# Two cross-attention blocks on Trainium2: the last norm's root moved behind the last MLP's first layer

**Profiler page.** The page is one execution under the profiler, slowest core; times in us unless marked ns, Lnnn a source line. Parts: engine busy times, 40 slices in busy tenths (PEclk is TensorE's granted clock), DMA queues, the critical chain, the costliest instruction groups (busy, mean ns, idle before and its releaser), DMA issues.

```text
span 168.6 us, 3013 instructions; the slowest of 8 cores (164.1 to 168.6 us)
## 1 busy us (share of the span) xinstructions
PE 151.0 (90%) x1122; PEld 115.8 (69%) x1122; DVE 103.4 (61%) x211; ACT 84.2 (50%) x155; POOL 74.2 (44%) x97
## 2 busy tenths in 40 slices
PE   6697886999999996999977989969998999989993
PEld 2354564587788865779867469949986675746992
DVE  0542483328984569899686555557888875315841
ACT  3034234333635161654749169944888668363520
POOL 4305666887848983620460790033998000010000
PEclk9999999999999999999997599999999999999999
DMA  4799999999999749999200000000000000000001
GB/s 78 253 313 334 322 294 338 335 331 327 320 296 270 264 111 313 258 336 299 84 0 0 0 0 0 4 0 0 0 0 2 4 0 4 2 0 0 4 0 62
DMA packets 6642, 23.43 MB, mean 139 GB/s; under 512 B 739, under 2 KB 1763, under 8 KB 5988
## 3 DMA queue, kind: packets, MB, share of 16 engines
q1 hardware_dynamic: 6628, 23.24, 43.8%
HBM read 22.98 MB, written 0.26 MB: 138 GB/s over the span
## 4 chain that ended last, share of the span: by engine, by line
PE 46%; issue 17%; POOL 17%; DVE 6%; DMA 6%; ACT 4%; SPq 2%; POOLq 1%; DVEq 0%
PE ps L457 39%; DMA rowc<-in_bo 6%; POOL w_lo L357 5%; POOL rowc L383 5%; POOL bvw L374 3%; PE ps L569 2%; DVE hT_lo L1142 1%; SPq L299 1%; ACT Kst L989 1%; PE ps L525 1%; PE ps L487 1%; ACT gT L984 1%; PE ps L522 1%; DVE pn L1108 1%; DVE pT_lo L1085 1%
## 5 line engine op out<-in xcount | busy, mean ns | idle before, releaser
L383 POOL TENSOR_TENSOR rowc<-rowc,bvw 128x256 f32<-128x256 f32 x32 | 24.5, 767 | 2.3
L374 POOL TENSOR_TENSOR bvw<-ring,consts 128x1024 f32<-128x1024 f32 x8 | 15.2, 1901 | 7.1 <-DMA ring<-in_wo 6.0
L457 PE MATMUL ps<-ring,ctxT 128*64 128x256 f32 x128 | 15.7, 383 | 1.4 <-DMA ring<-in_wk 1.4
L357 POOL TENSOR_TENSOR w_lo<-ring,w_hi 128x2048 fp32r<-128x2048 f32 x3 | 13.7, 4577 | 5.9 <-ACT w_hi L945 5.7
L349 POOL TENSOR_TENSOR rstd<-vareps,mhalf 128x2 f32<-128x2 f32 x4 | 2.8, 708 | 30.6 <-DVE vareps L1283 20.4
L1255 DVE TENSOR_REDUCE mx<-ps 128x2 f32<-128x640 f32 x16 | 13.0, 823 | 1.8 <-PE ps L457 1.3
L457 PE MATMUL ps<-warm 128*128 128x512 bf16 x42 | 12.9, 456 | 1.3 <-POOL warm L336 1.3
L457 PEld LDWEIGHTS ps<-ring,ctxT 128*64 128x64 f32 x128 | 9.1, 136 | 6.5 <-issue 2.0
L457 PE MATMUL ps<-VW_hi,pT_hi 128*128 128x256 f32 x32 | 10.1, 316 | 1.4 <-DVE pT_lo L1085 1.4
L906 ACT ACTIVATE fold_raw<-ps 128x514 f32<-128x514 f32 x8 | 4.8, 597 | 12.5 <-PE ps L457 12.5
L1026 ACT ACTIVATE plat<-ps 128x512 f32<-128x512 f32 x16 | 8.7, 595 | 4.5 <-PE ps L457 4.5
(11 more groups left out here) (177 smaller groups left out, 421.9 us busy)
## 6 DMA issues: line engine op xcount, KB each, us to landing
ring<-in_wq SPq DMA_DIRECT2D x8, 514.0 KB, 20.0
ring<-in_wk SPq DMA_DIRECT2D x8, 512.0 KB, 19.9
ring<-in_wv SPq DMA_DIRECT2D x8, 512.0 KB, 19.6
ring<-in_wo SPq DMA_DIRECT2D x8, 512.0 KB, 19.1
ring<-in_wmlp SPq DMA_DIRECT2D x4, 1024.0 KB, 12.1
l1w<-in_l1w SPq DMA_DIRECT2D x1, 1024.0 KB, 12.6
rows_bc<-in_rows SPq DMA_DIRECT2D x4, 128.0 KB, 11.8
x_sb<-in_x SPq DMA_DIRECT2D x1, 256.0 KB, 3.8
```

The lines of the kernel that those rows point to most:

```text
L357: nc.gpsimd.tensor_tensor(w_lo[n][:, W_HALF[half]], w_full[n][:, W_HALF[half]], w_hi[n][:, W_HALF[half]].bitcast(F32), ALU.subtract).then_ ...
L374: nc.gpsimd.tensor_tensor(bvw[:], wring(g, "o").rearrange("p (h d) -> p h d", d=D), const("biasv", g * GH, (g + 1) * GH).unsqueeze(2).broa ...
L383: nc.gpsimd.tensor_tensor(rowc[:, g // NG], rowc[:, g // NG], bvw[:, h], ALU.add).then_inc(sem("rowc_done"), 1)
L457: return pe.matmul(o, w, r, start=start, stop=stop, **k)
```

**Starting point.**

- median of three runs: 180.69 us (180.18 to 180.74)
- span of the profiled execution, slowest core (core 5): 168.6 us
- spans of the 8 cores in it: 164.1 to 168.6 us
- mean granted TensorE clock of core 2 (164.1 us), core 5 (168.6 us): 1.000, 0.980
- TensorE busy, products: 151.0 us (90%), x1122
- VectorE, ScalarE, GpSimd busy: 103.4, 84.2, 74.2 us

**Computes.**

```python
def rmsnorm(x, w):
    var = jnp.mean(jnp.square(x), axis=-1, keepdims=True)
    return x * jax.lax.rsqrt(var + EPS) * w
...
attn_out = attn_out @ out_w + out_b + residual
out = rmsnorm(attn_out, postnorm_w)
out = jax.nn.gelu(out @ mlp_w1 + mlp_b1) @ mlp_w2 + mlp_b2
return out + residual
```

**Change tried.** The out-projection's products swap their operands, so that the result stands turned, features on partitions. Its bias and the residual come in through `latTb`, which GpSimd prepares, as it does `xb` for the output. ScalarE and VectorE make the high and low halves straight from PSUM, with the norm's weight as a factor per partition, and the last MLP's first layer works on rows that aren't yet divided by their root mean square. The squares are summed over partitions by products with a column of ones; GpSimd's power follows; two transposes of a broadcast spread the root along the free axis, and ScalarE copies it to `rstd_row`. VectorE multiplies each first-layer chunk by it on the way to SBUF, ScalarE's gelu reads from there, and ScalarE makes the high half of all chunks but the last. All of the first layer's products now stand ahead of the second layer's. The table load for the gelu stands earlier, and the 13 filler products of this MLP are left out.

```diff
@@ constants
+SUMB = 5
+LAST_FC1 = (1, 2, 3, 4, 6, 5, 1, 2)
-WARM_NORM, WARM_TURN = (5, 8), 5
+WARM_NORM, WARM_TURN = (5,), 5
+SPREAD_AT = 3
-ROWS_BC = ("b2_0", "b2_1", "vb", "ob")
+ROWS_BC = ("b2_0", "b2_1", "vb")
...
@@ GpSimd, behind low_weights(1, (0, 1))
+            nc.gpsimd.tensor_tensor(latTb[:], latT[:], const("ob").unsqueeze(2).broadcast_to([P, DC, Q]), ALU.add
+                                    ).then_inc(sem("latTb_done"), 1)
...
+            nc.gpsimd.tensor_tensor(xb[:], lat[:], rows_bc[:, 1, :].unsqueeze(1).broadcast_to([P, QT, D]), ALU.add
+                                    ).then_inc(sem("xb_done"), 1)
             root(3)
@@ TensorE
+            def last_fc1(f, m, passes):
+                if f == 0:
+                    pe.wait_ge(sem("w_lo_done1"), 1)
+                    for w, h in passes:
+                        pe.wait_ge(sem(f"y_{('hi', 'lo')[h]}{m}"), 1)
+                if f == 5:
+                    pe.wait_ge(sem("rstd_row_done"), 1)
+                wait(pe, "scaled_done", f - 5)
+                for w, h in passes:
+                    ins = mm(ps[:, LAST_FC1[f], 0:Q], fc1_w((w_hi, w_lo)[w][1], m, f), (hT_hi, hT_lo)[h][:, m, :],
+                             m == 0 and (w, h) == FC1_PASSES[0], m == 0 and (w, h) == FC1_PASSES[-1])
...
+            def last_fc2(f):
...
+                pe.wait_ge(sem("gTl_done"), FC + f + 1)
...
+            def square_sums():
+                pe.wait_ge(sem("square_done"), DC)
+                for u in range(QT):
+                    for m in range(DC):
+                        ins = mm(ps[:, SUMB, u:u + 1], squares[:, m, u * P:(u + 1) * P], ones[:, 0:1], m == 0, m == DC - 1)
+                ins.then_inc(sem("sums_mm"), 1)
+            def spread_roots():
+                pe.wait_ge(sem("rstd_done"), NORMS)
+                for u in range(QT):
+                    ins = pe.transpose(ps[:, SUMB, Q + u * P:Q + (u + 1) * P], rstd[:, u, :].broadcast_to([P, P]), ident[:])
+                ins.then_inc(sem("roots_mm"), 1)
+            def last_mlp():
+                for m in range(DC):
+                    for f in range(2):
+                        last_fc1(f, m, FC1_PASSES[:2])
+                square_sums()
+                for m in reversed(range(DC)):
+                    for f in range(2):
+                        last_fc1(f, m, FC1_PASSES[2:])
+                for f in range(2, FC):
+                    if f == SPREAD_AT:
+                        spread_roots()
+                    last_fc1(f, 0, FC1_PASSES[:2])
+                    last_fc1(f, 1, FC1_PASSES)
+                    last_fc1(f, 0, FC1_PASSES[2:])
+                for f in range(FC):
+                    last_fc2(f)
...
-                mm(ps[:, YB[u], 0:D], ident[:], xb[:, u, :], True, False)
+                mm(ps[:, YB[m], 0:Q], ident[:], latTb[:, m, :], True, False)
...
-                    ins = mm(ps[:, YB[u], 0:D], aT[:, c, u * P:(u + 1) * P], ow[:, c, :], False, c == DC - 1)
+                    ins = mm(ps[:, YB[m], 0:Q], ow[:, c, m * P:(m + 1) * P], aT[:, c, :], False, c == DC - 1)
@@ ScalarE
             raw(NG - 2)
+            A_(warm_act[:], ones[:, 0:1], ACT.Gelu_apprx_tanh)
             raw(NG - 1)
             turned_attn(0)
             turned_attn(1)
-            for u in range(QT):
-                act.wait_ge(sem("y_mm"), u + 1)
-                A_(squares[:, u, :], ps[:, YB[u], 0:D], ACT.Square, scale=float(D) ** -0.5, accum_out=meansq[:, u, :]
-                   ).then_inc(sem("square_done"), 1)
-            A_(warm_act[:], ones[:, 0:1], ACT.Gelu_apprx_tanh)
-            mlp(1, ACT.Gelu_apprx_tanh)
+            last_mlp()
...
+            def last_mlp():
+                act.wait_ge(sem("y_mm"), 1)
+                A_(hT_hi[:, 0, :], ps[:, YB[0], 0:Q], ACT.Copy, scale=const("norm", LAST_W, LAST_W + 1)).then_inc(sem("y_hi0"), 1)
+                for m in range(DC):
+                    if m:
+                        act.wait_ge(sem("y_hi1"), 1)
+                    A_(squares[:, m, :], ps[:, YB[m], 0:Q], ACT.Square, scale=float(D) ** -0.5).then_inc(sem("square_done"), 1)
+                act.wait_ge(sem("roots_mm"), 1)
+                A_(rstd_row[:], ps[:, SUMB, Q:2 * Q], ACT.Copy).then_inc(sem("rstd_row_done"), 1)
...
+                for f in range(FC):
+                    act.wait_ge(sem("scaled_done"), f + 1)
+                    A_(gT[:, f, :], scaled[:, f, :], ACT.Gelu_apprx_tanh, bias=const("b1", FC + f, FC + f + 1)
                        ).then_inc(sem("gelu_done"), 1)
+                    if f < FC - 1:
+                        act.wait_ge(sem("gelu_done"), FC + f + 1)
+                        A_(gT_hi[:, f, :], gT[:, f, :], ACT.Copy).then_inc(sem("gTh_done"), 1)
@@ VectorE
+            def last_mlp():
+                w = [const("norm", LAST_W + m, LAST_W + m + 1) for m in range(DC)]
+                dve.wait_ge(sem("y_mm"), DC)
+                V.tensor_scalar(hT_hi[:, 1, :], ps[:, YB[1], 0:Q], w[1], None, ALU.mult).then_inc(sem("y_hi1"), 1)
+                for m in range(DC):
+                    dve.wait_ge(sem(f"y_hi{m}"), 1)
+                    dve.wait_ge(sem("square_done"), m + 1)
+                    V.scalar_tensor_tensor(hT_lo[:, m, :], ps[:, YB[m], 0:Q], w[m], hT_hi[:, m, :].bitcast(F32), ALU.mult, ALU.subtract
+                                           ).then_inc(sem(f"y_lo{m}"), 1)
+                dve.wait_ge(sem("sums_mm"), 1)
+                V.tensor_scalar(vareps[:], ps[:, SUMB, 0:QT].unsqueeze(2), RMS_EPS, None, ALU.add).then_inc(sem("vareps_done"), 1)
+                dve.wait_ge(sem("rstd_row_done"), 1)
+                dve.wait_ge(sem("w_lo_done1"), 2)
+                def scale(f):
+                    dve.wait_ge(sem("fc1_mm"), FC + f + 1)
+                    V.tensor_tensor(scaled[:, f, :], ps[:, LAST_FC1[f], 0:Q], rstd_row[:], ALU.mult
+                                    ).then_inc(sem("scaled_done"), 1)
+                scale(0); scale(1)
+                for f in range(FC):
+                    if f == FC - 1:
+                        dve.wait_ge(sem("gelu_done"), FC + f + 1)
+                        V.tensor_copy(gT_hi[:, f, :], gT[:, f, :]).then_inc(sem("gTh_done"), 1)
+                    dve.wait_ge(sem("gTh_done"), FC + f + 1)
+                    V.tensor_tensor(gT_lo[:, f, :], gT[:, f, :], gT_hi[:, f, :].bitcast(F32), ALU.subtract
+                                    ).then_inc(sem("gTl_done"), 1)
+                    if f + 2 < FC:
+                        scale(f + 2)
...
-            dve.wait_ge(sem("lat_done"), QT)
-            V.tensor_tensor(xb[:], lat[:], ob_row.unsqueeze(1).broadcast_to([P, QT, D]), ALU.add).then_inc(sem("xb_done"), 1)
...
-            mlp(1, lat[:], out_sb, "out_made")
+            last_mlp()
```

More of the change, by code:

```diff
@@ L84 @@
 OUTB_LAST, YB, FREE = 1, (0, 7), 5
-WARM_BANK = (KV, FREE)
+SUMB = 5
+LAST_FC1 = (1, 2, 3, 4, 6, 5, 1, 2)
+WARM_BANK = (KV,)
 TURNS = [("h", 0), ("kv", 0), ("p", 0), ("p", 1), ("p", 2), ("p", 3), ("h", 1), ("p", 4), ("p", 5), ("p", 7), ("h", 2)]
@@ L100 @@
 for _name, _width in (("bk", LAYERS * H), ("bv", LAYERS * H), ("biask", LAYERS * H), ("biasv", LAYERS * H),
-                      ("norm", NORMS * 2 * DC), ("b1", 2 * FC), ("qb", DC), ("kb", DC), ("head", 2)):
+                      ("norm", NORMS * 2 * DC), ("b1", 2 * FC), ("qb", DC), ("kb", DC), ("ob", DC), ("head", 2)):
     CONSTS[_name] = (_at, _at + _width)
@@ L104 @@
 NCONST = _at
-ROWS_BC = ("b2_0", "b2_1", "vb", "ob")
+LAST_W = (NORMS - 1) * 2 * DC
+ROWS_BC = ("b2_0", "b2_1", "vb")
 L1W = ("q", "k", "v", "o")
@@ L138, in build_program @@
         rstd = sb("rstd", [P, QT, 1])
-        meansq = sb("meansq", [P, QT, 1])
         z_sb = sb("z_sb", [P, QT, D])
@@ L165, in build_program @@
         aT = sb("aT", [P, DC, Q])
-        squares = sb("squares", [P, QT, D])
+        squares = sb("squares", [P, DC, Q])
         out_sb = sb("out_sb", [P, QT, D])
+        latTb = sb("latTb", [P, DC, Q])
+        rstd_row = sb("rstd_row", [P, Q])
         ring_s = ExitStack()
@@ L262, in build_program @@
         w_full = [ring[n][:, 0:2 * FC * D] for n in range(2)]
+        scaled = ring[1][:, 0:FC * Q].rearrange("p (f q) -> p f q", q=Q)
         w_hi = [w_hi0[:], w_hi1[:]]
@@ L450, in _ @@
             low_weights(1, (0, 1))
+            pool.wait_ge(sem("latT_done"), DC)
+            nc.gpsimd.tensor_tensor(latTb[:], latT[:], const("ob").unsqueeze(2).broadcast_to([P, DC, Q]), ALU.add
+                                    ).then_inc(sem("latTb_done"), 1)
+            pool.wait_ge(sem("lat_done"), QT)
+            pool.wait_ge(sem("rows_in"), 16 * len(ROWS_BC))
+            nc.gpsimd.tensor_tensor(xb[:], lat[:], rows_bc[:, 1, :].unsqueeze(1).broadcast_to([P, QT, D]), ALU.add
+                                    ).then_inc(sem("xb_done"), 1)
             root(3)
@@ L599, in turn_norm @@
             def turn_norm(n):
[L601 to L604, removed]
+                turn_bank_free("h", n)
                 for qt in range(QT):
```

(124 more changed lines are left out.)

**Predicted.** The prediction took the tail as one dependent chain, with ScalarE replacing TensorE as its pace: products 3.9 us earlier, only partly kept, last product near 163.1 instead of 165.52, gaining 2.3 us. It forecast 178.4 us, between 176.9 and 180.2.

**Effect.** Run time went down by 1.5%.

| | before | after |
|---|---|---|
| median of four runs | 180.44 us (180.03 to 180.74) | 177.55 us (177.19 to 177.90) |
| ratio after to before, 95% interval | | 0.9847 (0.9813 to 0.9881) |
| span of the profiled execution | 168.6 us | 175.8 us |

The change makes the kernel faster by 1.5%, 2.9 us. The two spans go the other way, because the two profiled executions had different granted TensorE clocks: 1.00 in the tail of the first, 0.81 in this one. In the timed runs the slowest cores had a mean granted clock of about 0.84 with either kernel (for the kernel before, in the runs timed beside the experiments), so the trace of after, and further down a second trace of before, stand nearer to the timed runs.

A forecast was written before the change was run, and what follows sets the result against it.

The forecast's parts named there:

- Products start 3.9 us earlier: Last MLP's first products begin on unscaled halves near 150.0 us instead of 153.88, some 3.9 us earlier.
- TensorE pays 0.9 us for sums and spreading, and waits 0.3 us: In the tail, the root's sums and spreading cost TensorE about 0.9 us, plus perhaps 0.3 us of waiting.
- The root ready at 153.8, 4.3 us behind the first result: Root's side chain: squares to 150.7, sums to 151.5, power to 152.8, spreading and copy to 153.8; only then scaling starts.
- ScalarE becomes the pace at 0.95 us a chunk: In the last MLP, gelu, copy and hand-overs take 0.95 us a chunk, against 0.72 for its six products.
- The gain of 2.3 us: The tail's last product comes near 163.1 us instead of 165.52, given as a gain of 2.3 us.
- The two end times in it, 165.52 and 163.1: Time of the tail's last product: 165.52 us before the change, near 163.1 forecast after it.
- Without the fillers TensorE's clock falls in the tail: Strongest way to the other side: the tail's clock falls without filler products, making 182.9 us; slower overall had 0.08.
- The price that the prediction named, 4.5 us: Cores' spans differ by up to 4.5 us if the tail's clock falls; less the 2.3 gain, 182.9 us.
- The moved additions and the table load fall into idle time: The additions moved to GpSimd and the earlier table load fall into idle time.

**Why the prediction was right, and where a step of it missed.**

**The main cause.** The kernel is 2.9 us faster (180.44 to 177.55 us) because the last MLP's first-layer products no longer wait for the norm's root. Compared at one granted clock, 0.81 (a second trace of the kernel before against the trace of the kernel after), the stretch from the last out-projection products to the output's addition fell from 18.34 to 15.58 us, by 2.76. With the root put back ahead of the products, and fillers so that the clock held, it took 17.60 us. So 2.02 of the 2.76 us are the early start, net: the first product comes 3.35 us sooner (1.47 instead of 4.82 us behind the out-projection), and 1.33 are given back, since the sums and the spreading now stand inside the stream (14.11 us from the first product to the output's addition, against 12.78). The other 0.74 us come with the rest of the change: a shorter way to the first product when the root does come first (4.82 us against 5.38, 0.56), and a stream of products that is 0.17 shorter (12.78 against 12.95). The turned result, the halves straight from PSUM and the order of the products weren't tried one by one, so their shares aren't shown.

**Products start 3.9 us earlier.** Right. At one clock the first product moved from 5.38 to 1.47 us behind the out-projection, by 3.91 us; across the two clocks it is 5.13 to 1.47. At 1.00, for which it was forecast, it is about 3.8: 5.13 before, and 1.36 on the two cores at 1.00 of the kernel after without the root, whose way to the first product is the same.

**TensorE pays 0.9 us for sums and spreading, and waits 0.3 us.** Near in sum, 1.2 us against the 1.33 by which the stream grew, but by luck, as each part missed: it paid 0.98 us for the sums (159.76 to 160.74) and 0.26 for the spreading, and waited for nothing. With the whole root left out the stretch fell by 0.86 us only, as TensorE then waited for a low half that the sums had covered, and the stream of products was 0.47 us longer than without a gap.

**The root ready at 153.8, 4.3 us behind the first result.** Late by 0.7 us: the copy ended 5.04 us behind the start of the first half's copy (157.99 to 163.03). From the end of the squares (159.42) to the end of their sums (160.87), which stood behind eight products in TensorE's queue, went 1.45 us, where the prediction had 0.8. The delay cost nothing at 0.81, by the next point.

**ScalarE becomes the pace at 0.95 us a chunk.** This step failed. A chunk took ScalarE 0.89 us, TensorE 0.80 for six products at 0.133 each. ScalarE does run slower than one layer's products, but it starts while three of the first layer's eight chunks are still to come. At the end its last low half lay ready 0.67 us before TensorE came to it, and TensorE was never idle after its first product. So TensorE was the pace. With the root left out the gelus started 2.39 us sooner, and the end moved by 0.86. The clock has a part in this: the sum was made from products at a granted 1.00, 0.12 us each, and the slowest cores run at 0.81. At 1.00 no trace of the changed kernel was taken, so which engine is the pace there isn't shown. An estimate from the kernel without the root says that it may be ScalarE, as predicted. Without the root the last low half was 2.19 us ahead of TensorE at 0.81; gelus 2.39 us later and products 0.86 us later leave 0.66, which is the 0.67 measured. On the cores of the same execution at 1.00 the lead was only 1.09 us, and the same two shifts would leave it 0.4 us short.

**The gain of 2.3 us.** Right in direction, somewhat small: 2.9 measured, 2.76 of it in the stretch. The predicted 178.4 us stood 0.85 above the 177.55. The sum took the tail of before at 16.81 us, as it is at 1.00; at 0.81 it is 18.34. The two end times in it, 165.52 and 163.1, are 2.4 apart and not 2.3. That the forecast came so near is in part luck, since it put the end of the stretch by an engine that wasn't the pace at the clock of the slowest cores. How large the gain is at 1.00 isn't shown: the one core of the timed runs of the changed kernel with a mean clock of 1.000 took 161.2 us, such cores of the kernel before 164.0 to 166.9.

**Without the fillers TensorE's clock falls in the tail.** It didn't in the changed kernel, where it stayed at 0.81. The mechanism is real all the same. The kernel before, with its 13 fillers alone left out, idled ahead of the products (busy 1.33 of 4 us), its clock fell to 0.55, and the stretch took 19.25 to 20.41 us instead of 18.34. The changed kernel may do without fillers because real products stand where they stood: with the root put back ahead of them and no fillers, its clock fell to 0.50, and the stretch took at least 18.86 us instead of the 17.60 with fillers. The price that the prediction named, 4.5 us, was the difference between the spans of two cores; in this stretch it was 0.9 to 2.1 us.

The Trainium skill, page "TensorE: Matmul & The Clock Gate", Part 1, says that the throttled clock is the default and that activity releases it. The trace of the kernel before without its fillers agrees: the granted clock was 0.54 to 0.55 behind the idle time and 0.81 again after products had run.

**The moved additions and the table load fall into idle time.** Right, as far as the trace of the kernel after shows: GpSimd was done with the additions 24.34 us before the root's power, and ScalarE, behind the load, still waited 2.51 us for the last transposed attention output.

**What to carry to other kernels.**

A factor per row that a linear layer only carries through can be applied behind that layer: the products start on the unscaled rows, and the whole chain of reductions, roots and spreading moves beside them; what is left to pay is its own time on the engine that bounds. Before fillers are taken out, look at whether real work takes their place, since the clock that they hold can be worth more than their time (here 0.9 to 2.1 us against nothing, as they stood where TensorE waited anyway). And read the granted clock of the trace before making a sum from it: a sum made at 1.00 sizes TensorE's share too small when the slowest cores run at 0.81.
